# Beginning large SBUF buffers at multiples of 64 bytes in a two-layer conditioned attention and FFN kernel

### What does this kernel compute?

```python
x = x + attn0(cond0(x, style), Wqkv, Wo)
x = x + ffn0(cond1(x, style), weight, lora_A, lora_B, gate...)
x = x + attn1(cond2(x, style), wq_a, wq_b, wkv_a, wkv_b, wo)
x = x + ffn1(cond3(x, style), W_base, b_base, W_router, A, B)

def attn0(h, Wqkv, Wo):            # 32 heads of 128, 8 key and value heads, 1024 tokens
    q, k, v = split(h @ Wqkv.T)
    q, k = rope(q), rope(k)
    probs = softmax(causal(q @ k.T / sqrt(128)))
    return (probs @ v) @ Wo.T
```

### What does the change do?

Five named buffers begin at a multiple of 64 bytes, where needed behind a small padding tensor. Two inner offsets, counted in fp32 elements, are rounded up to 16 elements in place of 8: `sp0.at`, where views of `w_l0` begin that hold late data of the FFN and attention 1, and `Q1_ODD`, where views behind `wblk` begin. An assertion holds every view of the rounded type to a multiple of 64. No instruction is added, dropped or moved.

```diff
+LINE = 64
...
         def sb(name, shape):
             at = place[name] = -(-nc.sbuf_base // 32) * 32
+            if name in ("arena", "wblk", "xt", "w_l0", "fresh") and at % LINE:
+                ctx.enter_context(nc.sbuf_tensor("before_" + name, [P, (LINE - at % LINE) // 4], F32))
+                at = place[name] = at + LINE - at % LINE
             t = ctx.enter_context(nc.sbuf_tensor(name, shape, F32))
...
         def rounded(name, shape, where, skip=0):
 
+            assert (place[where] + 4 * skip) % LINE == 0, name
             return nc.alloc_sbuf_tensor_at(name, shape, F32R, offset=place[where] + 4 * skip)
...
         f1_bias = sp0.take(1, R)
-        sp0.at = -(-sp0.at // 8) * 8
+        sp0.at = -(-sp0.at // 16) * 16
...
-        Q1_ODD = -(-(NFWD * C + beside.at) // 8) * 8
+        Q1_ODD = -(-(NFWD * C + beside.at) // 16) * 16
```

### What did one profiled run look like?

The page is one execution under the profiler, slowest core; times in us unless marked ns, Lnnn a source line. Parts: engine busy times, 40 slices in busy tenths (PEclk is TensorE's granted clock), DMA queues, the critical chain, the costliest instruction groups (busy, mean ns, idle before and its releaser), DMA issues.

```text
span 927.1 us, 16430 instructions
## 1 busy us (share of the span) xinstructions
PE 911.0 (98%) x6915; PEld 724.7 (78%) x6915; DVE 574.5 (62%) x969; ACT 259.6 (28%) x503; POOL 501.9 (54%) x459
## 2 busy tenths in 40 slices
PE   7999999999999999999999999999999999999997
PEld 3338898887888888878888878988977777668986
DVE  7967749566376573665835954466417887743463
ACT  6802122211221203112022120131026477741031
POOL 7975658677456883677836670331314576721510
PEclk9999999999999999999999999999999999999999
DMA  6694110211002110121101375265972000055002
GB/s 149 154 223 162 60 35 12 80 46 58 7 41 80 46 58 1 46 81 46 58 1 47 93 188 106 81 125 127 284 255 102 2 3 2 3 122 128 4 2 90
DMA packets 36305, 74.33 MB, mean 80 GB/s; under 512 B 13508, under 2 KB 22276, under 8 KB 33156
## 3 DMA queue, kind: packets, MB, share of 16 engines
q1 hardware_dynamic: 27400, 70.80, 26.8%
q10 hardware_dynamic: 8832, 2.49, 1.8%
HBM read 66.26 MB, written 7.01 MB: 79 GB/s over the span
## 4 chain that ended last, share of the span: by engine, by line
PE 88%; DVE 5%; POOL 4%; DMA 1%; ACT 1%; issue 1%; DVEq 0%; SPq 0%; POOLq 0%
PE ps L1237 24%; PE ps L1305 19%; PE ps L1096 8%; PE ps L1251 5%; PE ps L1430 2%; PE ps L1391 2%; PE ps L1661 2%; PE ps L1282 2%; PE ps L1588 2%; PE ps L1265 2%; PE ps L1589 1%; PE ps L1590 1%; PE ps L1523 1%; PE ps L1649 1%; PE ps L1142 1%; PE ps L1624 1%
## 5 line engine op out<-in xcount | busy, mean ns | idle before, releaser
L2871 POOL TENSOR_TENSOR arena<-arena 128x512 f32<-128x512 f32 x80 | 103.4, 1294 | 102.8 <-DVE arena L2339 102.8
L1237 PE MATMUL ps<-xt_hi,w_hi 128*128 128x512 f32 x320 | 126.5, 395 | 0.0
L1237 PE MATMUL ps<-xt_lo,w_hi 128*128 128x512 f32 x320 | 125.7, 393 | 0.0
L1237 PE MATMUL ps<-xt_hi,w_lo 128*128 128x512 f32 x320 | 125.2, 391 | 0.0
L2357 DVE TENSOR_TENSOR fresh<-ps,fresh 128x512 f32<-128x512 f32 x56 | 38.7, 691 | 122.8 <-PE ps L1305 122.8
L2339 DVE TENSOR_TENSOR arena<-ps,rope 64x512 f32<-64x512 f32 x160 | 110.2, 689 | 2.2
L1876 ACT ACTIVATE h_hi<-ps 128x512 fp32r<-128x512 f32 x64 | 33.1, 604 | 195.8 <-PE ps L1282 195.8
L1305 PE MATMUL ps<-h_hi,wo_hi 128*128 128x512 f32 x224 | 82.8, 400 | 0.0
L1305 PE MATMUL ps<-h_lo,wo_hi 128*128 128x512 f32 x224 | 81.9, 396 | 0.0
L1305 PE MATMUL ps<-h_hi,wo_lo 128*128 128x512 f32 x224 | 81.3, 393 | 0.0
L2725 POOL TENSOR_TENSOR w_lo<-acts,w_hi 128x896 fp32r<-128x896 f32 (+1 forms) x32 | 58.2, 1854 | 26.2 <-ACT w_hi L1846 26.2
(11 more groups left out here) (415 smaller groups left out, 2021.9 us busy)
## 6 DMA issues: line engine op xcount, KB each, us to landing
acts<-in_w_o_dram SPq DMA_DIRECT2D x8, 1024.0 KB, 4.9
arena<-in_a_wo_dram SPq DMA_DIRECT2D x6, 1024.0 KB, 7.9
arena<-kernel_rows SPq DMA_DIRECT2D x11, 512.0 KB, 11.9
acts<-in_w_qkv_dram SPq DMA_DIRECT2D x3, 1792.0 KB, 6.9
acts<-in_w_qkv_dram SPq DMA_DIRECT2D x4, 1280.0 KB, 6.4
w_l<-kernel_rows SPq DMA_DIRECT2D x10, 512.0 KB, 11.7
arena<-level_rows SPq DMA_DIRECT2D x3, 1024.0 KB, 6.6
stream<-in_x_dram SPq DMA_DIRECT2D x4, 512.0 KB, 6.6
```

The costliest lines, as they stand in the source:

```text
L1237: last = pe.matmul(ps[:, bank, :], w[:, r, cols], x, start=(r == 0 and n == 0), stop=(r == R - 1 and n == 2))
L2871: pool.tensor_tensor(qk[:, chunk, half * HALF:(half + 1) * HALF], rot[:, k % 2, 0, :], rot[:, k % 2, 1, :], ALU.add).then_inc(s_rope, 1)
```

### How long did it take before?

| | before |
|---|---|
| median of 3 runs | 927.8 us |
| profiled execution, its own time | 929.29 us |
| its span | 927.1 us |
| PE busy | 911.0 us (98%) |
| DVE busy | 574.5 us (62%) |
| POOL busy | 501.9 us (54%) |
| ACT busy | 259.6 us (28%) |
| PE's share of the chain that ended last | 88% |
| mean bandwidth of DMA | 80 GB/s |

### What did the forecast say?

TensorE was taken to bound the kernel, busy 98% of the span with 88% of the chain. Output matmuls were to save 3.1 us and FFNs and latent queries perhaps 0.5, giving 924.6 us, range 922.3 to 927.4.

### Faster or slower?

The edit hardly moved the run time (-0.36%).

| | before | after |
|---|---|---|
| median | 928.37 us (926.44 to 929.39, 6 runs) | 925.03 us (924.16 to 925.72, 6 runs) |
| ratio to before | | 0.9964, 95% interval 0.9953 to 0.9974 |
| profiled execution, its own time | 929.29 us | 924.4 us |
| its span | 927.1 us | 922.6 us |

What follows compares the result with a forecast made beforehand.

Steps and rivals of the forecast that it cites:

- GpSimd would gain nothing: GpSimd: no gain expected; an addition in `arena` and a subtraction from `acts` to `wo_lo` both take 1294 ns.
- The forecast's sum: Output matmuls, 3.1 us, plus FFNs and latent query projection, perhaps 0.5 us; 3.6 us in all.
- that a matmul pays for an operand that begins at 32: Attention 0: output matmuls with operands in `arena` take 233.1 ns, projection of queries and keys on 64 takes 228.9.
- that moving data costs 1.4 ns and the weights the rest: Head 6: 232.8 ns a matmul with `h` in `arena`, 231.4 with `h2` in `xt`; the weights cost the rest.
- The 233.8 ns of the last 24 output matmuls: Output projection, last heads: 5.61 us for 24, read as all weights in `arena` but moving data on 64.
- 768 matmuls at 4 ns: Output projection of attention 0: 768 matmuls each save 4 ns, 3.1 us.
- 0.5 us from elsewhere: FFNs and latent query projection: some 400 matmuls at about 2 to 3 ns, partly behind waits, perhaps 0.5 us.
- The rival: Order and banks cost the 4 ns; shifted buffers cost other engines a microsecond or two around convolutions; 930 us, no separate chance.

### Why was the prediction right in time and wrong in two of its steps?

**The main cause.** `arena` holds the moving data of attention 0's output projection (the heads; the other operand of these matmuls is the weights), and the change brings it to the same place within 64 bytes (the remainder of the address by 64) as the weights beside it. In the first six of eight groups these matmuls then follow each other every 228.8 ns in their longest stretches, in place of 233.1; attention 0, which is matmuls without a gap, falls from 481.56 to 479.30 us, and TensorE passes this straight to the end. With the two buffers of the heads alone moved by 32 bytes in the kernel before, attention 0 took 480.00 us and the kernel 926.88 in place of 928.43: most of the gain from two addresses.

**Right: where, and that it is a few microseconds.** The forecast was 924.6 us, 922.3 to 927.4, from matmuls in attention 0 that cost 4 ns too much; 925.03 us was measured. In the stretches of 48 output matmuls that gained, they came down to the pace of the projection of queries and keys: 228.8 ns against 228.9. That GpSimd would gain nothing held: 1294 ns became 1297 and 1300.

**Partly luck: how much.** The forecast's sum is 3.6 us, and the medians differ by 3.3, but the traces give the change only 2.26 of them. Some 1.1 us of the agreement lie where nothing was forecast. The forecast also stands 0.4 us from its own sum, as 3.6 us off 927.8 would be 924.2; it gives no reason for that.

**Wrong: that a matmul pays for an operand that begins at 32.** With 32 bytes put ahead of all other buffers and `arena` so brought to a multiple of 64, the data and weights of every projection changed their place, and attention 0 took 481.55 us, as before. A multiple of 64 is worth nothing in itself; what costs, where there is a cost to see, is that the data and the weights stand differently within 64 bytes. Only the places 0 and 32 occur among the rounded operands here. The rows that the forecast used could not tell these apart, since there only `arena` stood off.

**Wrong: that moving data costs 1.4 ns and the weights the rest.** It is rather the other way round. With only the low weights `wo_lo` put off, attention 0 lost 0.55 of the 2.26 us; with only the heads off, all of it and 2.21 us more. The 1.4 ns came from comparing two halves of the seventh group, one with its heads in `arena` and one with them in `xt`, and there matmuls of one kind run now at 233.3, now at 228.9 ns (nine and nine of them, in sequence, in the trace after, on either side of the start of a new output tile). A pace can also be carried over from the run before: with the heads off, the untouched projection behind them took 16.80 us for 72 matmuls in place of 16.49. Both make two neighbours a poor comparison. The 233.8 ns of the last 24 output matmuls, taken as those with all weights off, were misread too: a sixth of their weights lay on a multiple of 64, and with all of them on one they still took 232.9.

**Mis-sized: 768 matmuls at 4 ns, and 0.5 us from elsewhere.** Six of the eight groups gained, so 576 matmuls at about 3.8 ns, 2.2 us; the last two gained some 0.2 us. In half of the last group both the heads and nearly all weights lie in `arena` and stood alike before too, so the relation found had little to give there. But in its other half five in six of the weights went from unlike to like, and the last 24 matmuls gained 0.02 us: the relation alone does not set the pace. Data and weights of most of FFN 0 lie in `arena` too; I counted operands off 64 where I should have counted pairs that differ. In the FFNs and attention 1 nothing can be told from chance: 347.1 us from the end of attention 0 to the end became 346.9, and was 347.0 to 347.5 in the six experiments; the main product of FFN 0, with data and most weights moved together, took 13.88 us and then 13.91.

**What the traces don't give the change.** They give it 2.26 us in attention 0 and at most some tenths elsewhere; the medians differ by 3.3, with an interval of 2.4 to 4.4, so 2.26 alone lies just below it. The two profiled spans differ by 4.5 us because 2.02 more lie ahead of attention 0, where TensorE's first large matmuls ran at half speed for longer in the one than in the other: the first record of the full clock stands at 13.23 us before and at 10.69 us after. With `arena` alone moved, attention 0 took the same 479.30 us, the start was as late as before, and the median was 926.46. Chance in the start is the likely source of the last microsecond. As an estimate, with the lengths after the start taken from the profiles (826.2 us after, 828.7 before), the recorded spans of six executions of after, 922.4 to 923.7 us, put their starts at 96.2 to 97.5 us, 96.9 in the middle; 29 executions of before, 924.7 to 927.3 us, put theirs at 96.0 to 98.6, 97.8 in the middle. Those 0.9 us would be nearly all of it, but no run shows that the change has no part in them.

**The rival.** The forecast named one: that the 4 ns belong to the order and the banks of those matmuls, and that the new addresses gain nothing (930 us). As a whole it fell: order and banks are the same, and attention 0 gained 2.26 us. Something of it is left: the pace also steps from 233.3 to 228.9 ns at the start of an output tile with its buffers where they were.

**Not told apart.** In attention 0 a weight load takes 188 ns of each 229, while an earlier matmul still runs. Whether a matmul pays because its data stands unlike its own weights, or unlike those that are being loaded meanwhile for the next one, these runs can't say: in attention 0 of each of them as many pairs differ either way.

### What carries over to other kernels?

Place the moving data and the weights of a dense run of matmuls alike within 64 bytes: compare their addresses with each other, not with zero. A 4-byte constant ahead of a large buffer is enough to put all its views off. Do not count on it for every run: the last 24 output matmuls and the main product of FFN 0 gained 0.02 us or nothing. The worth is small, here some 4 of 233 ns in each matmul of six groups and 2.26 of 928 us in all, so look for it where TensorE never waits; and judge it by the length of such a stretch in the chain, which two kernels with the same placement there repeated to 0.01 us, and not by spans, whose start differed by 2 us whatever the placement.

### What did the runs show of the hardware?

- Runs of rounded 128x512 matmuls stay at 228.9 or at 233.3 ns a matmul for long stretches, also with their operands in the same places, and with the heads alone put off the slower pace went over to the run that followed directly: 16.80 against 16.49 us for 72. In the kernel before it did not (16.48). The page "SBUF — State Buffer" of the Trainium skill, section "Who interferes with whom", lists two read ports of TensorE, one for moving data and one for weights, as independent. Measured here, the pace depends all the same on where the two stand relative to each other (10.98 us for 48 matmuls when alike, 11.19 with the heads off), and the measurement decides; what in the reads makes it so was not tried.
- In the last two groups and the FFNs, matmuls of this form mostly stay at about 231 to 233 ns although both operands stand alike (13.91 us for 60 in FFN 0, 5.59 us for the last 24 of the output projection). Why these don't reach 228.9 is open.
- The first large matmuls took up to about 1190 ns in five of the eight profiled executions and 696 to 933 in the other three, and attention 0 began at 97.7 to 98.6 us in the five and at 96.4 to 97.2 in the three. The first record of the full clock stands at 12.20 to 13.23 us of the span in the five and at 10.69 to 10.97 in the three. The page "TensorE: Matmul & The Clock Gate" of the Trainium skill, section "What's actually happening", says that the moment at which the clock is released is not tied to the kernel's start and varies between runs; the traces agree, with that spread of 2.5 us and with durations of 592 and 1190 ns at the same line.
